# A new order in the tables of a gated cross-attention and feed-forward layer, with 58 unread products in place of 38

### What does this kernel compute?

```python
# x (4, 2048, 512), ctx (4, 77, 1024), 8 heads of 64; gate and up weights (1408, 512), down (512, 1408)
def reference(x, ctx, mask, g_xattn, g_ffn, b, w_gate, w_up, w_down):
    x = x + tanh(g_xattn[0]) * attention(ctx, layernorm(x), mask, b)  # keys, values: halves of ctx
    x = x + tanh(g_ffn[0]) * ffn(layernorm(x), w_gate, w_up, w_down)
    return x

def fp4_linear(x, w):             # blocks of 16 along the input dimension
    return einsum('bsk,nk->bsn', fp4_quant_dequant(x), fp4_quant_dequant(w))

def fp4_quant_dequant(x):
    scale = max(max(abs(block)) / 6, 1e-12)
    return nearest_of(0, .5, 1, 1.5, 2, 3, 4, 6)(abs(x / scale)) * sign(x) * scale

def ffn(x, w_gate, w_up, w_down):
    return fp4_linear(silu(fp4_linear(x, w_gate)) * fp4_linear(x, w_up), w_down)
```

### What does the change do?

Five tables of steps are put in another order; the steps are the same, but for the unread products (W) of TensorE. The diff, cut to the first lines of the tables:

```diff
 SYNC_STEPS = """
-XD0 KD0 XD1 XD2 V0 XD3 WD0 WD1 XD4 WA2 XD5 XD6 WD2 WB2 WA3 WE2 WD3 WB3 XD7 WE3 WA4 WD4 WA5 WB4 WE4 WA6 WD5 WB5 WD6
...
+XD0 KD0 XD1 XD2 V0 XD3 WD0 WD1 XD4 WA2 WD2 XD5 XD6 WB2 WA3 WE2 WD3 WB3 XD7 WE3 WA4 WD4 WA5 WB4 WE4 WA6 WB5 WD5 WE5
...
 VECTOR_STEPS = """
-LN0 LA0 B0 KC0 KC1 LN1 LA1 LN2 SM0 LA2 LN3 SM1 LA3 WS0 SM2 WI0 SM3 WS1 YR0 LN4 YM0 WI1 YA0 YR1 WQ0 YM1 SM4 YA1 SM5
-LA4 Z0 WS2 ZA0 YR2 WI2 YM2 LN5 YR3 SM6 YA2 YR4 YM3 LA5 WL0 WQ1 YA3 SM7 XS0 YM4 XI0 SM8 YA4 YR5 WS3 Z1 WI3 ZA1 WL1 XQ0
-YM5 LN6 YA5 LA6 YR6 WQ2 WL2 XS1 SM9 SM10 YM6 XI1 YA6 WL3 YR7 Z2 SM11 XQ1 YR8 YM7 YM8 YR9 YA7 ZA2 YA8 XL0 YR10 YM9 WS4
...
+LN0 LA0 B0 KC0 KC1 LN1 LA1 SM0 SM1 LN2 LA2 LN3 LA3 SM2 SM3 WS0 YR0 WI0 YM0 YR1 YA0 YM1 WS1 SM4 WI1 WQ0 SM5 YR2 YA1
+LN4 YM2 Z0 WS2 LA4 WI2 ZA0 YA2 YR3 LN5 SM6 WL0 LA5 YM3 WQ1 SM7 YA3 YR4 XS0 YM4 XI0 Z1 YA4 ZA1 YR5 WS3 SM8 WI3 YM5 WL1
+XQ0 LN6 YA5 LA6 YR6 SM9 WQ2 SM10 XS1 YM6 WL2 XI1 YA6 YR7 WL3 YM7 YR8 SM11 XQ1 Z2 YM8 ZA2 YA7 YA8 YR9 XL0 YM9 YR10 YA9
...
 GPSIMD_STEPS = """
-LP0 LP1 LP2 LP3 WU0 WG0 WU1 XP0 LP4 LP5 WG1 XU0 WU2 XP1 XG0 LP6 WG2 XU1 WU3 XG1 XP2 WF2 WG3 XU2 WF3 XP3 XG2 XP4 LP7
...
+LP0 LP1 LP2 LP3 WU0 WG0 WU1 LP4 XP0 LP5 WG1 XU0 XP1 WU2 XG0 LP6 WG2 XU1 WU3 XG1 XP2 WF2 WG3 XU2 WF3 XP3 XG2 LP7 XP4
...
 SCALAR_STEPS = """
-Q0 TH0 QC0 VC0 Q1 EX0 QC1 EX1 PC0 Q2 PC1 EX2 Q3 QC2 WR0 PC2 EX3 QC3 EX4 PC3 EX5 PC4 WH0 WR1 PC5 XN0 Q4 EX6 QC4 EX7
-PC6 Q5 WH1 PC7 XR0 EX8 QC5 WR2 PC8 WH2 XN1 WH3 Q6 EX9 EX10 PC9 XR1 PC10 XH0 EX11 WC2 PC11 WR3 XN2 QC6 XH1 WC3 XR2
...
+Q0 QC0 Q1 TH0 EX0 QC1 EX1 VC0 PC0 Q2 PC1 EX2 QC2 Q3 PC2 EX3 WR0 QC3 PC3 EX4 EX5 PC4 PC5 WH0 WR1 Q4 EX6 XN0 QC4 EX7
+PC6 Q5 PC7 WH1 XR0 EX8 QC5 XN1 WR2 PC8 WH2 EX9 EX10 WH3 Q6 PC9 XR1 PC10 XH0 EX11 WC2 PC11 WR3 XN2 QC6 XH1 WC3 EX12
...
 TENSOR_STEPS = """
-W18 KT0 W5 QT0 GT0 W2 SC0 SC1 QT1 PT0 SC2 SC3 PT1 PV0 QT2 PV1 QT3 PT2 SC4 SC5 PV2 PT3 SC6 PT4 WT0 PV3 PT5 PV4 W1 PV5
-SC7 QT4 PT6 SC8 PT7 WT1 SC9 PV6 QT5 PV7 W1 PT8 WT2 W1 WT3 PV8 SC10 W8 PT9 SC11 PT10 XT0 PV9 PV10 PT11 W2 XT1 QT6 PV11
-GU0 SC12 GU1 PT12 SC13 GU2 XT2 PV12 PT13 GU3 QT7 PV13 XT3 GU4 SC14 HT0 SC15 GU5 PT14 GU6 PT15 XT4 PV14 PV15 GU7 HT1
...
+W14 KT0 GT0 W3 QT0 W2 SC0 W7 SC1 QT1 W2 PT0 SC2 SC3 PT1 PV0 QT2 PV1 PT2 SC4 QT3 PV2 SC5 PT3 W10 PV3 PT4 SC6 PT5 WT0
+PV4 PV5 SC7 QT4 W1 PT6 W3 SC8 W1 PT7 WT1 PV6 SC9 QT5 PV7 W6 PT8 WT2 SC10 PV8 WT3 W4 PT9 W1 SC11 PT10 XT0 PV9 PV10
+PT11 W4 XT1 QT6 PV11 GU0 SC12 GU1 PT12 SC13 GU2 XT2 PV12 PT13 GU3 PV13 QT7 XT3 GU4 SC14 SC15 HT0 GU5 PT14 GU6 PT15
...
```

More of the change, by code:

```diff
@@ L215 @@
 SYNC_STEPS = """
-XD0 KD0 XD1 XD2 V0 XD3 WD0 WD1 XD4 WA2 XD5 XD6 WD2 WB2 WA3 WE2 WD3 WB3 XD7 WE3 WA4 WD4 WA5 WB4 WE4 WA6 WD5 WB5 WD6
-WE5 WA7 WB6 WA8 WE6 WA9 WB7 WE7 WD7 WA10 WD8 WB8 WB9 WE8 WA11 WE9 WD9 WB10 WD10 WA12 WB11 WE10 WA13 WE11 WB12 WA14
-WD11 WB13 WE12 WD12 WB14 WD13 WA15 WE13 WA16 WD14 WE14 WB15 WA17 WB16 WE15 WD15 WB17 WE16 WD16 WD17 WE17 OS0 OS1 OS2
+XD0 KD0 XD1 XD2 V0 XD3 WD0 WD1 XD4 WA2 WD2 XD5 XD6 WB2 WA3 WE2 WD3 WB3 XD7 WE3 WA4 WD4 WA5 WB4 WE4 WA6 WB5 WD5 WE5
+WA7 WD6 WB6 WE6 WA8 WB7 WD7 WA9 WE7 WB8 WA10 WD8 WB9 WE8 WE9 WD9 WA11 WD10 WB10 WA12 WE10 WA13 WB11 WB12 WA14 WD11
+WE11 WB13 WA15 WD12 WE12 WD13 WA16 WB14 WD14 WE13 WB15 WE14 WA17 WE15 WD15 WD16 WB16 WE16 WB17 WD17 WE17 OS0 OS1 OS2
 OS3 OS4 OS5 OS6 OS7
@@ L222 @@
 VECTOR_STEPS = """
-LN0 LA0 B0 KC0 KC1 LN1 LA1 LN2 SM0 LA2 LN3 SM1 LA3 WS0 SM2 WI0 SM3 WS1 YR0 LN4 YM0 WI1 YA0 YR1 WQ0 YM1 SM4 YA1 SM5
-LA4 Z0 WS2 ZA0 YR2 WI2 YM2 LN5 YR3 SM6 YA2 YR4 YM3 LA5 WL0 WQ1 YA3 SM7 XS0 YM4 XI0 SM8 YA4 YR5 WS3 Z1 WI3 ZA1 WL1 XQ0
-YM5 LN6 YA5 LA6 YR6 WQ2 WL2 XS1 SM9 SM10 YM6 XI1 YA6 WL3 YR7 Z2 SM11 XQ1 YR8 YM7 YM8 YR9 YA7 ZA2 YA8 XL0 YR10 YM9 WS4
-YA9 WQ3 XS2 YM10 YA10 XL1 XI2 WI4 SM12 Z3 YR11 ZA3 YM11 YA11 Z4 WS5 XQ2 SM13 LN7 LA7 ZA4 Z5 HM0 ZA5 XS3 XI3 HM1 WI5
-HS0 YR12 XL2 XQ3 XS4 HI0 XI4 YR13 YM12 YM13 YA12 HM2 HQ0 YA13 Z6 WQ4 XL3 ZA6 SM14 SM15 XS5 WS6 HM3 XQ4 HS1 XI5 HI1
@@ new lines @@
+LN4 YM2 Z0 WS2 LA4 WI2 ZA0 YA2 YR3 LN5 SM6 WL0 LA5 YM3 WQ1 SM7 YA3 YR4 XS0 YM4 XI0 Z1 YA4 ZA1 YR5 WS3 SM8 WI3 YM5 WL1
+XQ0 LN6 YA5 LA6 YR6 SM9 WQ2 SM10 XS1 YM6 WL2 XI1 YA6 YR7 WL3 YM7 YR8 SM11 XQ1 Z2 YM8 ZA2 YA7 YA8 YR9 XL0 YM9 YR10 YA9
+WS4 YM10 WQ3 XS2 XL1 YA10 WI4 XI2 LN7 SM12 YR11 Z3 YM11 YA11 Z4 ZA3 WS5 LA7 XQ2 SM13 HM0 ZA4 XS3 HM1 HS0 XI3 Z5 WI5
+ZA5 YR12 HI0 YM12 XQ3 XL2 XS4 YA12 YR13 XI4 YM13 WQ4 YA13 HQ0 WS6 HM2 XL3 HM3 HS1 SM14 HI1 SM15 WI6 XS5 Z6 HQ1 XQ4
+XI5 HL0 WS7 HM4 WQ5 WI7 HM5 YR14 ZA6 XQ5 HS2 YR15 HL1 HI2 XL4 YM14 YA14 HM6 HM7 HS3 XL5 XS6 YM15 YA15 HQ2 Z7 ZA7 XI6
@@ new lines @@
+HI3 WS8 WI8 HQ3 HM8 DO0 XQ6 WQ6 HL2 HM9 XS7 WS9 XI7 HS4 DO1 HL3 XQ7 WI9 HM10 HI4 XL6 WQ7 WS10 HM11 HQ4 DO2 WI10 HS5
+XL7 HI5 HM12 HM13 HS6 HI6 HQ5 WQ8 HL4 WS11 DO3 HL5 HQ6 HM14 HM15 WI11 HS7 HI7 WQ9 WS12 DO4 HQ7 WI12 HM16 HM17 HS8 HI8
+WQ10 DO5 HQ8 WS13 WI13 HL6 HL7 HM18 HM19 HS9 HI9 WS14 HL8 HM20 HM21 HQ9 HS10 HI10 WQ11 HQ10 WS15 DO6 HM22 HM23 HS11
+WI14 HI11 WI15 WQ12 HM24 HM25 HQ11 HL9 HS12 HI12 HL10 HQ12 WS16 HM26 HM27 HS13 HI13 HL11 WQ13 WI16 HQ13 HM28 HL12
+HM29 HS14 HL13 DO7 WS17 HM30 HI14 WQ14 WI17 HQ14 HM31 HS15 HI15 DO8 HM32 WQ15 DO9 HL14 HQ15 DO10 HM33 WQ16 HS16 HI16
@@ L238 @@
+HQ16 DO11 HM34 HL15 HM35 HS17 HI17 HQ17 HM36 HM37 HL16 HS18 HI18 DO12 HQ18 HM38 HM39 HS19 HI19 DO13 WQ17 HM40 HL17
+HS20 HQ19 DO14 HI20 HL18 HQ20 HM41 HS21 DO15 HI21 HQ21 HL19 HM42 HS22 HL20 DO16 HI22 HL21 HQ22 HM43 HS23 HI23 HQ23
+DO17 HM44 HS24 HL22 DO18 HL23 HI24 DO19 HM45 HM46 HQ24 HS25 HI25 HM47 HS26 HI26 HQ25 DO20 HL24 HL25 HQ26 DO21 HL26
+DO22 DO23
 """
 GPSIMD_STEPS = """
-LP0 LP1 LP2 LP3 WU0 WG0 WU1 XP0 LP4 LP5 WG1 XU0 WU2 XP1 XG0 LP6 WG2 XU1 WU3 XG1 XP2 WF2 WG3 XU2 WF3 XP3 XG2 XP4 LP7
@@ L246 @@
+XU3 WU4 XG3 HU0 XP5 XU4 HG0 WG4 HU1 WU5 XG4 XU5 HG1 WG5 XG5 XP6 WF4 HU2 WF5 HG2 XU6 HU3 WU6 XP7 XG6 HG3 WG6 XU7 WU7
+XG7 HU4 WG7 HG4 WF6 WF7 HU5 WU8 HG5 HU6 WU9 WG8 HG6 HU7 WG9 HG7 WU10 HU8 WF8 WG10 HG8 WF9 HU9 WF10 WU11 HG9 HU10 WG11
+HG10 WU12 WF11 HU11 WG12 HG11 HU12 WU13 HG12 WU14 HU13 WG13 HG13 WF12 WF13 WG14 HU14 HG14 WU15 WF14 HU15 WG15 HG15
+WU16 HU16 WF15 HG16 WG16 WF16 WU17 HU17 HG17 HU18 HG18 HU19 WG17 HG19 HU20 HG20 WF17 HU21 HG21 HU22 HG22 HU23 HG23
 HU24 HG24 HU25 HG25 HU26 HG26
@@ L249 @@
 SCALAR_STEPS = """
-Q0 TH0 QC0 VC0 Q1 EX0 QC1 EX1 PC0 Q2 PC1 EX2 Q3 QC2 WR0 PC2 EX3 QC3 EX4 PC3 EX5 PC4 WH0 WR1 PC5 XN0 Q4 EX6 QC4 EX7
-PC6 Q5 WH1 PC7 XR0 EX8 QC5 WR2 PC8 WH2 XN1 WH3 Q6 EX9 EX10 PC9 XR1 PC10 XH0 EX11 WC2 PC11 WR3 XN2 QC6 XH1 WC3 XR2
[L252 to L257, removed]
+Q0 QC0 Q1 TH0 EX0 QC1 EX1 VC0 PC0 Q2 PC1 EX2 QC2 Q3 PC2 EX3 WR0 QC3 PC3 EX4 EX5 PC4 PC5 WH0 WR1 Q4 EX6 XN0 QC4 EX7
+PC6 Q5 PC7 WH1 XR0 EX8 QC5 XN1 WR2 PC8 WH2 EX9 EX10 WH3 Q6 PC9 XR1 PC10 XH0 EX11 WC2 PC11 WR3 XN2 QC6 XH1 WC3 EX12
+XR2 SI0 PC12 SI1 XN3 EX13 Q7 XH2 PC13 XR3 XN4 SI2 WR4 QC7 HR0 XH3 XN5 XR4 SI3 EX14 HH0 EX15 HR1 PC14 SI4 WR5 PC15 XR5
+SI5 WC4 HH1 SI6 XH4 SI7 XN6 XH5 WC5 HR2 XR6 HH2 HR3 SI8 WR6 SI9 XN7 HH3 SI10 XH6 XR7 SI11 WC6 WR7 HR4 XH7 WC7 SI12
+SI13 HR5 WR8 HH4 SI14 HH5 HR6 SI15 WR9 SI16 HR7 SI17 WC8 HH6 WR10 HH7 HR8 SI18 WC9 WC10 SI19 HH8 SI20 HR9 SI21 WR11
+HR10 SI22 SI23 WC11 HH9 WR12 HR11 HH10 SI24 SI25 SI26 HR12 SI27 HH11 WR13 WC12 SI28 HR13 HH12 SI29 WR14 HH13 WC13
+SI30 WC14 SI31 HR14 SI32 HR15 WR15 HH14 HH15 SI33 WC15 WR16 SI34 HR16 WC16 SI35 HR17 SI36 SI37 HH16 WR17 SI38 HH17
+SI39 HR18 HR19 SI40 WC17 HH18 SI41 HR20 HH19 SI42 HH20 HR21 HH21 SI43 HR22 HH22 HR23 SI44 SI45 HH23 SI46 HR24 SI47
 HR25 HH24 HH25 HR26 HH26
@@ L261 @@
 TENSOR_STEPS = """
-W18 KT0 W5 QT0 GT0 W2 SC0 SC1 QT1 PT0 SC2 SC3 PT1 PV0 QT2 PV1 QT3 PT2 SC4 SC5 PV2 PT3 SC6 PT4 WT0 PV3 PT5 PV4 W1 PV5
-SC7 QT4 PT6 SC8 PT7 WT1 SC9 PV6 QT5 PV7 W1 PT8 WT2 W1 WT3 PV8 SC10 W8 PT9 SC11 PT10 XT0 PV9 PV10 PT11 W2 XT1 QT6 PV11
-GU0 SC12 GU1 PT12 SC13 GU2 XT2 PV12 PT13 GU3 QT7 PV13 XT3 GU4 SC14 HT0 SC15 GU5 PT14 GU6 PT15 XT4 PV14 PV15 GU7 HT1
[L265 to L269, removed]
+W14 KT0 GT0 W3 QT0 W2 SC0 W7 SC1 QT1 W2 PT0 SC2 SC3 PT1 PV0 QT2 PV1 PT2 SC4 QT3 PV2 SC5 PT3 W10 PV3 PT4 SC6 PT5 WT0
+PV4 PV5 SC7 QT4 W1 PT6 W3 SC8 W1 PT7 WT1 PV6 SC9 QT5 PV7 W6 PT8 WT2 SC10 PV8 WT3 W4 PT9 W1 SC11 PT10 XT0 PV9 PV10
+PT11 W4 XT1 QT6 PV11 GU0 SC12 GU1 PT12 SC13 GU2 XT2 PV12 PT13 GU3 PV13 QT7 XT3 GU4 SC14 SC15 HT0 GU5 PT14 GU6 PT15
+XT4 PV14 HT1 PV15 GU7 XT5 GU8 DN0 GU9 HT2 DN1 GU10 DN2 DN3 HT3 XT6 GU11 DN4 DN5 XT7 GU12 DN6 HT4 DN7 GU13 GU14 GU15
+HT5 GU16 DN8 DN9 HT6 GU17 DN10 HT7 DN11 GU18 GU19 DN12 HT8 GU20 GU21 DN13 GU22 GU23 HT9 HT10 DN14 GU24 GU25 GU26 HT11
+GU27 GU28 HT12 DN15 GU29 HT13 GU30 GU31 DN16 DN17 GU32 HT14 DN18 DN19 GU33 DN20 HT15 DN21 GU34 DN22 DN23 GU35 HT16
+DN24 DN25 GU36 GU37 GU38 HT17 GU39 DN26 DN27 HT18 GU40 DN28 DN29 GU41 HT19 DN30 HT20 DN31 GU42 DN32 DN33 HT21 GU43
+DN34 DN35 HT22 GU44 HT23 DN36 DN37 GU45 DN38 DN39 GU46 GU47 DN40 DN41 HT24 HT25 DN42 DN43 HT26 DN44 DN45 DN46 DN47
 """
```

### Where does the old version spend its time?

The page is one execution under the profiler, slowest core; times in us unless marked ns, Lnnn a source line. Parts: engine busy times, 40 slices in busy tenths (PEclk is TensorE's granted clock), DMA queues, the critical chain, the costliest instruction groups (busy, mean ns, idle before and its releaser), DMA issues.

```text
span 256.3 us, 4305 instructions; the slowest of 8 cores (251.8 to 256.3 us)
## 1 busy us (share of the span) xinstructions
PE 247.8 (97%) x1324; PEld 210.5 (82%) x1324; DVE 176.0 (69%) x479; ACT 130.7 (51%) x270; POOL 190.0 (74%) x185
## 2 busy tenths in 40 slices
PE   7899988999999999999999999999999999999994
PEld 5599877888888888888888888888888989878973
DVE  3799999589898988866685726675644654453563
ACT  2899998579988163622553335436142423111230
POOL 7448897959999999989899999998489471511140
PEclk9999998599999999999999999999999999999999
DMA  6960535355523455182156372304231000011123
GB/s 137 322 207 13 152 116 196 92 99 169 156 82 88 138 157 190 23 281 82 54 152 177 108 207 83 107 9 123 72 104 63 0 0 3 0 41 42 43 83 123
DMA packets 14295, 27.50 MB, mean 107 GB/s; under 512 B 5670, under 2 KB 5926, under 8 KB 14272
## 3 DMA queue, kind: packets, MB, share of 16 engines
q1 hardware_dynamic: 14264, 27.22, 35.8%
q10 hardware_dynamic: 8, 0.00, 0.0%
HBM read 24.17 MB, written 3.05 MB: 106 GB/s over the span
## 4 chain that ended last, share of the span: by engine, by line
PE 82%; DMA 6%; DVE 4%; POOL 4%; issue 1%; ACT 1%; SPq 1%; DVEq 0%; POOLq 0%
PE gu L1068 16%; PE gu L1070 16%; PE gu L1069 16%; PE tr L978 7%; PE down L1092 7%; PE down L1094 7%; PE down L1093 7%; DMA h<-ctx_kv 3%; PE att L1041 2%; DMA w_spread<-spread 2%; DMA spread<-w_scales 2%; POOL w_in L603 1%; PE att L1028 1%; POOL w_in L648 1%; PE gu L1028 1%
## 5 line engine op out<-in xcount | busy, mean ns | idle before, releaser
L1068 PE MATMUL gu<-wgu_hi,xT_hi 128*128 128x512 f32 (+1 forms) x192 | 74.3, 387 | 0.0
L1070 PE MATMUL gu<-wgu_hi,xT_lo 128*128 128x512 f32 (+1 forms) x192 | 72.1, 376 | 0.0
L1069 PE MATMUL gu<-wgu_lo,xT_hi 128*128 128x512 f32 (+1 forms) x192 | 72.0, 375 | 0.0
L432 DVE TENSOR_SCALAR codes<-codes 128x544 uint16<-128x544 uint16 (+3 forms) x53 | 25.4, 480 | 27.0 <-ACT codes L677 26.9
L776 ACT ACTIVATE h<-gu 128x256 f32<-128x256 f32 (+1 forms) x48 | 17.2, 364 | 51.0 <-PE gu L1070 40.0
L1070 PEld LDWEIGHTS gu<-wgu_hi,xT_lo 128*128 128x128 f32 x192 | 36.6, 190 | 6.7
L1068 PEld LDWEIGHTS gu<-wgu_hi,xT_hi 128*128 128x128 f32 x192 | 36.8, 191 | 6.0
L1069 PEld LDWEIGHTS gu<-wgu_lo,xT_hi 128*128 128x128 f32 x192 | 36.6, 191 | 5.9
L603 POOL TENSOR_TENSOR h<-codes,scales 128x512 f32<-128x512 f16 (+2 forms) x27 | 23.9, 887 | 20.8 <-DVE codes L432 19.4
L603 POOL TENSOR_TENSOR h<-h,scales 128x512 f32<-128x512 f32 (+2 forms) x27 | 24.3, 901 | 17.5 <-DVE scales L807 17.4
L656 POOL TENSOR_TENSOR w_in<-codes,w_spread 128x1024 f32<-128x1024 f16 (+1 forms) x16 | 35.2, 2201 | 2.6 <-DVE codes L432 2.4
(11 more groups left out here) (108 smaller groups left out, 473.9 us busy)
## 6 DMA issues: line engine op xcount, KB each, us to landing
w_in<-w_by_chunks SPq DMA_DIRECT2D x15, 512.0 KB, 4.8
w_rows<-w_by_rows SPq DMA_DIRECT2D x13, 512.0 KB, 4.0
w_spread<-spread SPq DMA_DIRECT2D x6, 512.0 KB, 5.0
x<-x SPq DMA_DIRECT2D x8, 256.0 KB, 6.4
w_spread<-spread SPq DMA_DIRECT2D x8, 256.0 KB, 3.3
out<-x SPq DMA_DIRECT2D x8, 256.0 KB, 2.0
spread<-w_scales SPq DMA_DIRECT2D x26, 32.0 KB, 2.0
w_rows<-w_by_rows SPq DMA_DIRECT2D x3, 256.0 KB, 3.0
```

Source lines behind the costliest of these rows:

```text
L432: engine.tensor_scalar(run_of(bits, m, CODE_ROW), gapped_code(bits, m), ROUNDER, ROUNDER, ALU.add, ALU.subtract).then_inc(done, 1)
L1068: pe.matmul(dst, xT_hi[:, t, k, :], hi, start=(k == 0), stop=False)
L1069: pe.matmul(dst, xT_hi[:, t, k, :], lo, start=False, stop=False)
L1070: last = pe.matmul(dst, xT_lo[:, t, k, :], hi, start=False, stop=(k == KD - 1))
```

### How fast was the old version?

| what | value |
|---|---|
| time, median of 3 | 256.69 us (256.26 to 258.59) |
| the profiled execution's own time | 258.07 us |
| its span, slowest core (7) | 256.3 us |
| spans of cores 0 to 7 | 252.1, 255.2, 252.7, 252.5, 252.0, 252.0, 251.8, 256.3 us |
| mean granted clock, cores 0 to 7 | 1.0, 0.993, 1.0, 1.0, 1.0, 1.0, 1.0, 0.985 |
| busy, core 7 | TensorE 247.8 us (97%), VectorE 176.0 (69%), ScalarE 130.7 (51%), GpSimd 190.0 (74%) |
| VectorE busy in 0 to 10, 10 to 20, 20 to 30, 30 to 40 us | 4.72, 9.66, 9.82, 9.86 us |
| TensorE busy in the same stretches | 7.56, 9.57, 9.77, 9.34 us |
| granted clock of core 7 in 40 to 47 and in 47 to 52 us | 0.75, 0.66 |

### What happened to the run time?

The edit cost 1.5% of the run time.

The changed kernel takes 260.53 us (median of 4, 258.35 to 261.93), the kernel before 257.64 us beside it (256.26 to 259.17). The ratio is 1.0147, with a 95% interval of 1.0083 to 1.0212: it is slower by 1.5%. The profiled execution took 258.35 us, its slowest core (2) 256.5 us of span. The spans of cores 0 to 7 are 254.8, 256.0, 256.5, 254.7, 254.1, 256.2, 254.3 and 255.6 us, their mean granted clocks 0.992, 0.999, 0.998, 0.993, 1.000, 0.998, 0.993 and 1.000.

The account below looks back on a forecast made before the run. The prediction took the start of the first gate and up product to set the end on an undisturbed core. It summed 256.7 + 1.2 (later start) - 1.5 (clock kept up) = 256.4 us, range 253.8 to 258.9.

Parts of the forecast that it names:

- What bounds the kernel: On an undisturbed core, the first gate and up product's start sets the end; it hangs on VectorE finishing piece 3's scales.
- Moving the statistics behind the maxima and adding seven products: At the start: VectorE idles 2.5 us instead of 1.3, so the chain to the first gate product comes 1.2 us later.
- The unread products later on: On TensorE: 20 more unread products, if they keep the clock up on more executions, bring back some 1.5 us of the median.
- The other outcome that was named: Filler keeps every core at full clock, start costs nothing: spans near 252.2 us, time 254.0 us; faster by over 1%: chance 0.17.

### Why the forecast of no change was wrong

The forecast was 256.4 us, no change to speak of; measured were 260.53 us against 257.64, a ratio of 1.0147.

**The main cause** is the new order in the first 16 us of two tables, TensorE's and VectorE's. With both put back and everything else left changed, 17 of the 20 added unread products among it, the kernel took 255.83 us, 0.9994 (0.9959 to 1.0029) of the kernel before. Each start alone, put into the kernel before, costs: TensorE's 0.81% and 1.8 us of mean core span, VectorE's 0.80% and also 1.8 us. Both together cost 2.3 us of core span in the changed kernel, less than their sum, and so does the idle time of VectorE from 7.5 to 20 us: 0.9 us more with its own start alone, 2.5 us more with TensorE's, 3.0 us more in the changed kernel.

- *What bounds the kernel: the start of the first gate and up product, behind VectorE's full queue.* Right. The median core starts that product at 47.5 us instead of 44.3, and from there to its end takes 207.9 us, where it took 208.0: the delay at the start arrives whole at the end, over 200 us later.
- *Moving the statistics behind the maxima and adding seven products cost 1.2 us, as VectorE idles 2.5 us where it idled 1.3.* The mechanism was right, and this is the step that was mis-sized: the idle time from 7.5 to 20 us was 4.5 us instead of 1.4 (medians of the cores), and the first product came 3.2 us later. Two things were left out of the sum. One is the clock: the seven products were priced at 0.129 us each, as a run of eight took later in the kernel at full clock; here, at half clock, seven took 1.70 us with their tail on seven of eight cores, and without them the first product came 1.5 us earlier. The other is the rest of VectorE's order. The sum counted one tile's statistics; the next tile's (0.66 us), which had stood between the first two maxima, and the first reduction of weight piece 0 (1.19 us), which had stood ahead of the third, moved back too. With VectorE's start alone in the kernel before, on the four cores where TensorE kept the full clock, VectorE idled 2.4 us and the first product came 1.2 to 1.6 us late: that half alone was worth the 1.2 us forecast for both. On the other four the granted clock fell to 0.50 near 22 us and the product came 2.5 to 3.1 us late.
- *Not in the forecast at all: what fewer products ahead of the first turns do to TensorE.* The changed kernel has 14 and 3 unread products in place of 18 and 5 ahead of its first two turns (transposes on TensorE), and all eight cores ran their first logits at half pace, where one did before. The number of products does it: with the broadcast of the gates, the seven products and VectorE's statistics put back, seven cores still ran at half pace, and with 18 and 5 products as well, one; nothing else differed ahead of the first logits. Over the nine kernels, one profiled execution of each, 44 of 48 cores ran at half pace with 14 and 3 products, and 2 of 24 with 18 and 5. Moving the broadcast ahead of the first turn is a cost beside it, with up to 1.1 us of waiting for its transfer and a first turn that starts 0.6 us later; putting it alone back gave 0.8 us of the first product and left six cores at half pace. On core 0 the granted clock fell from 1.00 to 0.50 shortly after 8 us. Of the clock gate the Trainium skill says (TensorE: Matmul & The Clock Gate, "What's actually happening") that "the default state is throttled, and activity releases the throttle". The trace agrees: on core 7 of the kernel before, the first 18 products took 4.02 us, 0.22 us each, where eight took 1.03 us later, and the levels on record are 0.50 and 1.00. Why the last few products make the difference no run here shows; the busy time of the stretch from 4 to 8 us does not sort the cores.
- *The unread products later on keep the clock up and give 1.5 us back.* This term came to nothing in the measured time. In the profiled execution no core took over 208.3 us from the first gate product to its end, where two had taken 209.0 and 209.4 us before. But in the other three executions of the changed kernel the slowest core had a mean granted clock of 0.979 to 0.986, like the core that had been slowest before (0.985). With both starts back, 3% of the cores' spans show a mean clock below 0.996, against 11% in the kernel before, and the slightly longer start costs no time; that the added products do this is not shown.
- *The other outcome that was named, 254.0 us, with a start that costs nothing.* The time went the other way.

What is left when both starts are back is 1.0 us of the first product and 0.5 us of core span. VectorE ends the scales of weight piece 3 at 32.95 us there and at 31.59 before. The rows name VectorE's order further on: two waits of 0.56 and 0.63 us for the products with the values, on all eight cores, where a reduction of 1.20 us had stood ahead of them before the change. No run puts that reduction back, nor the start of ScalarE's table, so this is read and not tested.

### What carries over to other kernels?

When an engine's queue is full for the next 30 us, idle time in front of that queue arrives at the end: here 3.0 us more of it made the first gate product 3.2 us late, and nothing behind it won that back. Filling one gap helps only if its filler does not leave another gap open: putting the statistics alone back into the first waits gave 0.15 us, because the third maximum then waited 1.49 us. Before unread products ahead of the first real ones are removed, look at how long the products behind them then take, on every core. And price a filler at the clock that TensorE has at that place, not at its price elsewhere in the trace.

### What did the runs show of the hardware that was not expected?

- With 18 and 5 unread products ahead of the first turns the first four logits products took 0.69 us on seven of eight cores; with 14 and 3, and nothing else different ahead of them, they took 1.15 us or more on seven of eight. Seven products of 256 columns took 0.93 us on a core at full pace (core 7 of the changed kernel with the statistics put back) and 1.70 us at half pace.
- The granted clock in the rows can read 1.00 while products take twice as long, where no change of the clock came before. The Trainium skill warns in TensorE: Matmul & The Clock Gate, "Seeing it yourself", not to trust single records of the clock; the window with 1.00 and seven products in 1.70 us agrees.
- A wait of 1.1 us on TensorE near 18 us was followed by half clock on one core (4) and not on another (5), in the same execution with VectorE's new start alone: the waits were 1.12 and 1.11 us, the busy times from 18 to 22 us 2.78 and 2.76 us, and the windows' clocks at 22 to 24 us 0.50 and 1.00.
